# Two passes over the sorted rest, by first and by second expert, in a linear-recurrence plus top-2 mixture-of-experts layer

## The chip, the cores and the metric

The kernel runs on one core of one Trainium2 chip, in float32. The metric is the device time of one execution in microseconds (us), as the median of several runs. TensorE is called PE below, VectorE DVE, ScalarE ACT, GpSimd POOL, and SyncE SP, as in the profile.

## The reference

Tokens: 8 sequences of 1024, model width 128, 8192 tokens in all, which the kernel holds as 64 blocks of 128. Two sublayers, each with its input added and a layer norm behind it.

```python
# first: gated linear recurrence
proj = rmsnorm(x) @ W_in                   # 128 -> 3*128: gate_a, gate_r, v
h_t  = sigmoid(gate_a) * h_(t-1) + (1 - sigmoid(gate_a)) * sigmoid(gate_r) * gelu(v) * lam
x    = layernorm(x + (x + h @ W_out))
# second: 8 experts, top 2 of a softmax over x @ router_w.T
h    = einsum('td,eid->tei', x, w1)        # 128 -> 512, for an expert
y    = h[..., 256:] * silu(h[..., :256])
out  = einsum('tei,ehi,te->th', y, w2, combine)   # combine: weight of the two chosen experts, else 0
x    = layernorm(x + (x + out))
```

## The kernel before

**Stages.** The first sublayer goes through 16 groups of 512 tokens (projections, gates, a scan on DVE, the output projection). Beside it, in 6 chunks (`CHUNK_GROUPS`), the router picks each token's two experts. A token's unordered pair of experts is its class: there are 28 (`CLASSES`, listed by `PAIRS`). Each class has its own region in the DRAM tensor `sorted_rows`; POOL scatters every block's rows there, one indirect DMA a block (`scatter`, L1065). A row carries the token's 128 values, its 8 expert weights, its number, and the scale and shift of its layer norm (`ROW` = 140 words).

**Plain blocks.** As soon as chunks are scattered, whole blocks of 128 tokens of one class can be loaded in a straight DMA from SP (`load_rows`). Two stages of them, `STAGES = ((3, 5), (4, 17))`: 5 blocks after three chunks, 17 in all after four (`EARLY`). The tables of where they lie are made on DVE by the functions `e_...`. Each needs two evaluations, one per expert.

**The rest.** After all chunks the other 47 blocks (`LATE`) are gathered row by row from POOL (`gather`, L1079), in the order of classes. Such a block can hold several classes, and is evaluated for each expert that it meets. `PAIRS` is a snake, so that neighbouring classes share an expert; the number of evaluations is fixed at its bound, `EVALS = 2 * 64 + 28 - 1` = 155. The functions `l_...`, `r_...` and `late_row` (`row_i`, L1964) make the table of rows, `p_...`, `late_prefix`, `n_...`, `late_table` and `eval_tables` that of block and expert of each evaluation, and engines load their offsets from these.

**One evaluation.** ACT copies the expert's up weights into a ring of four (`copy_up`, L1412), PE multiplies (`up`, four matmuls, L1270), ACT takes silu of one half (`gate`, L1422), DVE multiplies by the other (`product`, L2033), PE multiplies down (`down`, two matmuls, L1279), DVE adds the weighted result into the block (`add_rows`, L2064, the add below). Before a block's first evaluation ACT applies the layer norm (`x1`, L1365), PE transposes the block (`turn_rows`, L1235) and ACT copies it (`copy_rows`, L1416).

**A finished block.** A block is finished after evaluation 2b+1 when plain, else 2b+28. DVE takes its statistics (`out_stats`, L2069). They are closed in batches, `OUT_BATCHES`: seven of eight blocks, then 4, 2, 1, 1. For a batch DVE computes variances (`out_sums` to `out_var`, L2083 to L2100), POOL a power (`out_root`, L1087, the root below), DVE a shift (L2105) and the result of each block (`out`, L2112) in a ring of eight (`FIN_RING`), and POOL stores each block with an indirect DMA (`store`, L1092).

**Order.** Each engine runs its instructions in the order of `TIMETABLE`, a written-out table with a tick for every part and index; `run_parts` emits them by tick, and `PART_ORDER` breaks ties. The ticks only sort. An engine works strictly in that order and waits on semaphores. A wait at the head of an engine's queue holds all behind it.

## Time and profile before

| | us |
|---|---|
| median of 3 runs | 371.65 |
| lowest, highest | 369.91, 372.13 |
| the profiled execution, its own time | 371.12 |
| its span, first to last instruction record | 367.9 |
| PE busy | 335.2 (91%) |
| DVE busy | 273.6 (74%) |
| ACT busy | 272.6 (74%) |
| POOL busy | 226.1 (61%) |

The profiled execution took 3.2 us more than its span. Busy times are of the span; those of PE include a modelled pipeline end, so that the starts of its instructions are the better measure of its pace. Times in the rows below count from the start of the span.

### The profile page before, as it was taken

To read this page: it belongs to the slowest core of one execution; us is meant where nothing else is said; L and a number is where in the kernel's file an instruction comes from. 1 tells how busy PE (TensorE), PEld (TensorE's weight loads), DVE (VectorE), ACT (ScalarE), POOL (GpSimd) and SP (SyncE) were. 2 spreads that over 40 slices of the span, in tenths; PEclk is the share of its full clock that TensorE was granted. 3 is DMA by queue.
4 is the path that set the end of the run, shared out by engine and by line. 5 is a ranking of instruction groups with operands and counts; after the bars stand their busy time and mean duration, and the time that the engine had idled before them with its cause. 6 is when DMAs were issued, how large, how long until landed. Compare 5 with 4: busy or idle time off the path is not lost.

```text
span 367.9 us, 8732 instructions
## 1 busy us (share of the span) xinstructions
PE 335.2 (91%) x2533; PEld 290.3 (79%) x2533; DVE 273.6 (74%) x995; ACT 272.6 (74%) x711; POOL 226.1 (61%) x253
## 2 busy tenths in 40 slices
PE   7988999996999899999999999999999999999900
PEld 2464666753656798999999999999999999999900
DVE  5999999988977978985666555577685767868830
ACT  1558889887899978878977889997877676666400
POOL 7223586688878577767478777737572361616870
PEclk9999999999999989999999999999999999999975
DMA  6991010110122122312011112201110010100110
GB/s 194 293 282 62 1 49 16 41 49 23 49 70 64 49 65 78 95 41 56 26 51 43 57 56 58 61 11 55 46 34 25 10 53 0 45 16 24 51 36 7
DMA packets 19213, 21.54 MB, mean 59 GB/s; under 512 B 3688, under 2 KB 15344, under 8 KB 19168
## 3 DMA queue, kind: packets, MB, share of 16 engines
q0 software_dynamic: 5600, 12.16, 10.5%
q1 hardware_dynamic: 13568, 8.83, 8.7%
q8 instruction: 22, 0.36, 0.4%
q14 instruction: 23, 0.19, 0.2%
HBM read 12.19 MB, written 8.78 MB: 57 GB/s over the span
## 4 chain that ended last, share of the span: by engine, by line
PE 58%; DVE 4%; POOL 1%; issue 1%; POOLq 0%; DVEq 0%
PE ps_h L1270 29%; PE ps_u L1279 12%; PE ps_p L1270 7%; PE ps_t L1279 7%; DVE xr L2064 1%; POOL out L1092 1%; PE ps_q L1235 1%; PE ps_x L1235 1%; DVE y L2033 1%; PE ps_q L1182 1%; PE ps_t L1235 0%; DVE fin L2112 0%; DVE state L1577 0%; POOLq L678 0%; PE ps_q L1228 0%
## 5 line engine op out<-in xcount | busy, mean ns | idle before, releaser
L1270 PE MATMUL ps_h<-rows,w_up 128*128 (+1 forms) x1008 | 134.8, 277 | 0.1
L1270 PEld LDWEIGHTS ps_h<-rows,w_up 128*128 128x128 f32 x1008 | 123.6, 193 | 1.3 <-issue 0.9
L1412 ACT COPY w_up<-w_t 128x512 f32 x155 | 95.0, 615 | 11.4 <-PE ps_h L1270 7.9
L1065 POOL DMA_INDIRECT sorted_rows<-rows,slot_i x64 | 69.0, 1078 | 21.4 <-issue 18.3
L1092 POOL DMA_INDIRECT out<-fin,xr x64 | 63.1, 985 | 28.6 <-DVE fin L2112 14.9
L1422 ACT ACTIVATE silu<-ps_h 128x256 f32<-128x256 f32 x126 | 48.1, 383 | 31.0 <-PE ps_h L1270 29.8
L2064 DVE SCALAR_TENSOR_TENSOR xr<-ps_u,xr 128x128 f32 (+1 forms) x96 | 33.6, 350 | 40.3 <-PE ps_u L1279 36.2
L1279 PE MATMUL ps_u<-w_t,y 128*128 x384 | 61.7, 284 | 1.9 <-DVE y L2033 1.5
L2033 DVE TENSOR_TENSOR y<-silu,ps_h 128x256 f32<-128x256 f32 x126 | 51.8, 412 | 6.7 <-ACT silu L1422 5.9
L1079 POOL DMA_INDIRECT xr<-sorted_rows,row_i x47 | 45.2, 961 | 16.2 <-issue 14.1
L1279 PEld LDWEIGHTS ps_u<-w_t,y 128*128 128x128 f32 x384 | 51.1, 193 | 4.4 <-issue 3.3
L1143 PE MATMUL ps_p<-x_norm_t,w_in_sb 128*128 128x512 f32 x72 | 38.8, 620 | 4.7 <-ACT value L1324 2.6
L1087 POOL TENSOR_TENSOR out_rstd<-ln_tmp,minus_half 128x8 f32<-128x8 f32 (+3 forms) x11 | 14.7, 1333 | 35.3 <-DVE ln_tmp L2100 35.2
L1279 PE MATMUL ps_t<-w_t,y 128*128 x236 | 36.1, 275 | 0.0
L2064 DVE SCALAR_TENSOR_TENSOR xr<-ps_t,xr 128x128 f32 x59 | 20.6, 349 | 15.9 <-PE ps_t L1279 15.4
L1365 ACT ACTIVATE xr<-xr 128x128 f32<-128x128 f32 x64 | 31.3, 496 | 0.0
L1279 PEld LDWEIGHTS ps_t<-w_t,y 128*128 128x128 f32 x236 | 31.1, 192 | 0.0
L1270 PE MATMUL ps_p<-rows,w_up 128*128 x232 | 30.6, 275 | 0.0
L1270 PEld LDWEIGHTS ps_p<-rows,w_up 128*128 128x128 f32 x232 | 28.2, 192 | 0.0
L1053 POOL TENSOR_TENSOR rows<-z_sum,minus_half 128x4 f32<-128x4 f32 (+1 forms) x12 | 15.8, 1319 | 19.6 <-DVE z_sum L1505 19.4
L1346 ACT ACTIVATE square<-rows,minus_mean 128x128 f32<-128x128 f32 x64 | 24.9, 396 | 0.9 <-DVE rows L1582 0.9
L1156 PEld LDWEIGHTS ps_x<-w_mix,state 128*128 128x128 f32 x96 | 13.6, 190 | 11.5 <-DVE state L1577 7.7
(217 smaller groups left out, 547.0 us busy)
## 6 DMA issues: line engine op xcount, KB each, us to landing
rows<-in_L_attn_x SPq DMA_DIRECT2D x16, 256.0 KB, 5.1
xr<-sorted_rows SPq DMA_DIRECT2D x17, 70.0 KB, 1.8
xr<-in_L_ffn_w SPq DMA_DIRECT2D x1, 1024.0 KB, 14.4
sorted_rows<-rows,slot_i POOLq DMA_INDIRECT x64, 2.4
out<-fin,xr POOLq DMA_INDIRECT x64, 2.3
xr<-sorted_rows,row_i POOLq DMA_INDIRECT x47, 2.5
w_in_raw<-in_L_attn_W_in SPq DMA_DIRECT2D x1, 192.0 KB, 2.6
w_out_raw<-in_L_attn_W_out SPq DMA_DIRECT2D x1, 64.0 KB
```

Source lines behind the costliest of these rows:

```text
L1065: gp.indirect_dma_start(sorted_rows, bass.IndirectOffsetOnAxis(ap=slot_i[:, i:i + 1], axis=0), rows_i[:, i, :], None).then_inc(scattered[k ...
L1079: gp.indirect_dma_start(xr[:].bitcast(I32)[:, b, :], None, sorted_rows, bass.IndirectOffsetOnAxis(ap=row_i[:, b:b + 1], axis=0)).then_inc( ...
L1092: gp.indirect_dma_start(out_rows, bass.IndirectOffsetOnAxis(ap=xr[:].bitcast(I32)[:, b, TOKEN_AT:TOKEN_AT + 1], axis=0), fin[:, b % FIN_RI ...
L1143: nc.tensor.matmul(ps("project", i)[:], w_in_sb[:, k * D:(k + 1) * D], x_norm_t[:, g % 2, :], start=True, stop=True).then_inc(projected, 1)
L1270: last = nc.tensor.matmul(to[:, j * P:(j + 1) * P], w_up[:, m % H_RING, j * P:(j + 1) * P], xt_flat[:, bass.ds(at, D)], start=True, stop=True)
L1279: last = nc.tensor.matmul(ps("down", m)[:, 0:D], y[:, m % H_RING, j * P:(j + 1) * P], w_t[:, bass.ds(at + (2 * INTER + j * D), D)], start= ...
L1346: last = nc.scalar.activation(square[:, j, :], z[:, i, 0:D], ACT.Square, bias=minus_mean[:, 1, i:i + 1], scale=ROOT_D, accum_out=z_sum[:, ...
L1365: nc.scalar.activation(xr[:, b, 0:D], xr[:, b, 0:D], ACT.Identity, bias=xr[:, b, SHIFT_AT:SHIFT_AT + 1], scale=xr[:, b, SCALE_AT:SCALE_AT ...
L1412: nc.scalar.copy(w_up[:, m % H_RING, :], w_t[:, bass.ds(at, 2 * INTER)]).then_inc(w_up_ready, 1)
L1422: nc.scalar.activation(silu[:, m % H_RING, :], ps("up", m)[:, 0:INTER], ACT.Silu).then_inc(silu_ready, 1)
L2033: nc.vector.tensor_tensor(y[:, m % H_RING, :], silu[:, m % H_RING, :], ps("up", m)[:, INTER:2 * INTER], ALU.mult).then_inc(y_ready, 1)
L2064: nc.vector.scalar_tensor_tensor(x1_rows, ps("down", m)[:, 0:D], weight, x1_rows, ALU.mult, ALU.add).then_inc(added, 1)
```

## The change

- A third stage of plain blocks after the last chunk, `(6, 37)`: 37 plain blocks, and 27 in the rest. `LOAD_RING` goes from 4 to 8.
- The rest is evaluated in two passes. `PAIRS` is now in plain order of the first expert. Pass 1 goes over the 27 gathered blocks by first expert, at most 27 + 6 = 33 evaluations. The sums are kept beside the rows (`SUM_AT`, rows now 268 words), and POOL scatters each block into a new DRAM tensor `second_rows` in the order of the second expert (`put_back`). SP loads the 27 blocks back when all have landed (`load_back`), ACT applies the layer norm again to the row's values, PE turns them again, and pass 2 does the second expert, again in 33 evaluations.
- So there are 2 * 37 + 2 * 33 = 140 evaluations instead of 155, and 91 turns and `x1` instead of 64. The order is: 17 plain blocks (`AHEAD`), pass 1, 20 plain blocks (`BETWEEN`), pass 2. The sequence of finished blocks, by which the batches and the stores go, is the 37 plain blocks and then the 27 of pass 2 (`done_of`). Block n of pass 2 is finished after evaluation n+6 of its 33.
- DVE gets the tables of the third stage, of the second order (`s_...`), of the moves (`m_...`, `moves`) and a split of the weights (`w_...`, `split`), so that pass 1 uses a row's weight of its first expert and pass 2 the other.
- The `TIMETABLE` is written anew for all parts. What its rows do at two places is below.

```diff
-PAIRS = [(e, f) for e in range(E) for f in (range(e + 1, E) if e % 2 == 0 else range(E - 1, e, -1))]
+PAIRS = [(e, f) for e in range(E) for f in range(e + 1, E)]
-STAGES = ((3, 5), (4, 17))
+STAGES = ((3, 5), (4, 17), (6, 37))
-EVALS = 2 * TILES + CLASSES - 1
-LATE_EVALS = EVALS - 2 * EARLY
+AHEAD = STAGE_FIRST[-2]
+BETWEEN = 20
+PASS_EVALS = LATE + E - 2
+EVALS = 2 * EARLY + 2 * PASS_EVALS
+SUM_AT = ROW
+SUM_ROW = SUM_AT + D
-LOAD_RING = 4
+LOAD_RING = 8
+SPLIT = 4
-TABLE_STEP = 16
+TABLE_STEP = 19
...
+    "put_back": (
+        4014, 4041, 4068, 4095, 4122, 4149, 4405, 4432, 4459, 4486, 4513, 4540, 4567, 4594, 4621, 4648, 4675,
...
+def done_of(n):
+
+    first = AHEAD + BETWEEN
+    return (0, n) if n < first else (2, n - first) if n < first + LATE else (0, n - LATE)
...
+    second_rows = nc.dram_tensor("second_rows", [LATE * P, SUM_ROW], I32, kind="Internal").ap()
...
-        def last_eval(b):
+        def last_eval(n):
+
+            kind, b = done_of(n)
+            return last_of_pass(2, b) if kind else eval_no_of(0, 2 * b + 1)
+
+        def last_of_pass(kind, n):
+
+            return eval_no_of(kind, min(n + E - 2, PASS_EVALS - 1))
 
-            return 2 * b + 1 if b < EARLY else 2 * b + 2 + CLASSES - 2
+        def visit_of_eval(m):
 
-        def xt_of_eval(m):
+            kind, i = eval_of(m)
+            return visit_no(kind, min(i, LATE - 1) if kind else i // 2)
...
+            def load_back(b):
+
+                n = done_no(2, b)
+                sp_once.wait_ge(moved, 16 * LATE)
+                sp_once.wait_ge(x1_ready, visit_no(*done_of(n - LOAD_RING)) + 1)
+                sp.dma_start(late[:].bitcast(I32)[:, b, :], second_rows[b * P:(b + 1) * P, :]
+                             ).then_inc(early_loaded[n % LOAD_RING], 16)
...
+            def put_back(n):
+
+                gp_once.wait_ge(moves_known, 1 if n < FIRST_GATHERS else 2 + (n - FIRST_GATHERS) // TABLE_STEP)
+                gp_once.wait_ge(added, last_of_pass(1, n) + 1)
+                gp_once.wait_ge(weights_split, n // SPLIT + 1)
+                gp.indirect_dma_start(second_rows, bass.IndirectOffsetOnAxis(ap=move_i[:, n:n + 1], axis=0),
+                                      late[:].bitcast(I32)[:, n, :], None).then_inc(moved, 16)
...
+            def split(q):
+
+
+                b = slice(q * SPLIT, min((q + 1) * SPLIT, LATE))
+                for n in range(b.start, b.stop):
+                    dve_once.wait_ge(xr_ready[n % GATHER_RING], 16 * (n // GATHER_RING + 1))
+                after("w_mask", 0)
+                rest = late[:, b, WEIGHT_AT:WEIGHT_AT + E]
+                step("split", q, nc.vector.tensor_tensor(first_w[:, b, 1:1 + E], rest, is_first[:, b, :], ALU.mult))
+                after("split", q)
+                nc.vector.tensor_tensor(rest, rest, first_w[:, b, 1:1 + E], ALU.subtract).then_inc(weights_split, 1)
```

**POOL, middle of the program.** Names: `xr<-sorted_rows` (now `late<-sorted_rows`) is a gather, `out<-fin` a store, `out_rstd<-ln_tmp` an `out_root`, `second_rows<-late` a `put_back`; x with a number counts equal rows. Before, from the first gathers to the last:

```order
L1079 DMA xr<-sorted_rows,row_i 128x140 x14
L1087 TENSOR_TENSOR out_rstd<-ln_tmp,minus_half 128x8
L1079 DMA xr<-sorted_rows,row_i 128x140
L1092 DMA out<-fin,xr 8192x128 x8
L1087 TENSOR_TENSOR out_rstd<-ln_tmp,minus_half 128x8
L1079 DMA xr<-sorted_rows,row_i 128x140 x5
L1092 DMA out<-fin,xr 8192x128 x8
L1079 DMA xr<-sorted_rows,row_i 128x140 x22
```

Now, the same place, up to the stores that follow the last `put_back`:

```order
L1254 DMA late<-sorted_rows,row_i 128x140 x14
L1270 TENSOR_TENSOR out_rstd<-ln_tmp,minus_half 128x8
L1254 DMA late<-sorted_rows,row_i 128x140 x4
L1270 TENSOR_TENSOR out_rstd<-ln_tmp,minus_half 128x8
L1275 DMA out<-fin,xr 8192x128
L1254 DMA late<-sorted_rows,row_i 128x140 x9
L1263 DMA second_rows<-late,move_i 3456x268 x6
L1275 DMA out<-fin,xr 8192x128 x9
L1263 DMA second_rows<-late,move_i 3456x268 x21
L1275 DMA out<-fin,xr 8192x128 x2
```

The 27 moves stand where gathers stood, and the stores of the first blocks are spread among them.

**POOL, end of the program.** Before, the last two batches of eight and what follows:

```order
L1087 TENSOR_TENSOR out_rstd<-ln_tmp,minus_half 128x8
L1092 DMA out<-fin,xr 8192x128 x8
L1087 TENSOR_TENSOR out_rstd<-ln_tmp,minus_half 128x8
L1092 DMA out<-fin,xr 8192x128 x7
L1087 TENSOR_TENSOR out_rstd<-ln_tmp,minus_half 128x4
L1092 DMA out<-fin,xr 8192x128 x4
L1087 TENSOR_TENSOR out_rstd<-ln_tmp,minus_half 128x2
L1092 DMA out<-fin,xr 8192x128
L1087 TENSOR_TENSOR out_rstd<-ln_tmp,minus_half 128x1 x2
L1092 DMA out<-fin,xr 8192x128 x4
```

Now, from the root of blocks 40 to 47 in the sequence of finished blocks. Ahead of these rows stand the root of blocks 32 to 39, five stores of plain blocks and two of pass 2:

```order
L1270 TENSOR_TENSOR out_rstd<-ln_tmp,minus_half 128x8
L1275 DMA out<-fin,late 8192x128 x8
L1270 TENSOR_TENSOR out_rstd<-ln_tmp,minus_half 128x8
L1275 DMA out<-fin,late 8192x128 x4
L1270 TENSOR_TENSOR out_rstd<-ln_tmp,minus_half 128x4
L1275 DMA out<-fin,late 8192x128
L1270 TENSOR_TENSOR out_rstd<-ln_tmp,minus_half 128x2
L1275 DMA out<-fin,late 8192x128 x2
L1270 TENSOR_TENSOR out_rstd<-ln_tmp,minus_half 128x1
L1275 DMA out<-fin,late 8192x128
L1270 TENSOR_TENSOR out_rstd<-ln_tmp,minus_half 128x1
L1275 DMA out<-fin,late 8192x128 x9
```

The roots now stand further ahead of the stores of their blocks: when the last root is taken, nine stores are still to come, where before there were four.

**DVE, end of the program.** `y<-silu` is `product`, `xr<-ps_` (now `late<-ps_`) an add, `out_bn<-` statistics, `fin<-` the result of a block; ISA and TENSOR_LOAD rows are reads of the offset tables. Before:

```order
L2105 SCALAR_TENSOR_TENSOR out_shift<-ln_tmp,out_rstd 128x4
L2033 TENSOR_TENSOR y<-silu,ps_p 128x256
L2112 TENSOR_SCALAR fin<-xr,out_rstd,out_shift 128x128 x2
L919 TENSOR_LOAD dve_table
L2064 ISA
L2064 SCALAR_TENSOR_TENSOR xr<-ps_u,xr 128x128
L2033 TENSOR_TENSOR y<-silu,ps_h 128x256
L2112 TENSOR_SCALAR fin<-xr,out_rstd,out_shift 128x128
L2069 BN_STATS out_bn<-xr 128x6
L2064 ISA
L2064 SCALAR_TENSOR_TENSOR xr<-ps_t,xr 128x128
```

Now, at about the same distance from the end:

```order
L1056 TENSOR_LOAD dve_table
L2368 ISA
L2368 SCALAR_TENSOR_TENSOR late<-ps_t,late 128x128
L2373 BN_STATS out_bn<-late 128x6
L2368 ISA
L2368 SCALAR_TENSOR_TENSOR late<-ps_u,late 128x128
L2331 TENSOR_TENSOR y<-silu,ps_h 128x256
L2373 BN_STATS out_bn<-late 128x6
L2409 SCALAR_TENSOR_TENSOR out_shift<-ln_tmp,out_rstd 128x8
L2331 TENSOR_TENSOR y<-silu,ps_h 128x256
L2416 TENSOR_SCALAR fin<-late,out_rstd,out_shift 128x128 x6
```

Between two products there now stand the statistics of two blocks and, behind the shift of a batch, six results in a row, the sixth of which needs the store of the block eight before it to have landed.

## Rows read from the trace of the kernel before

**Rows 1.** The page: busy time of each engine, and the chain that ended last by engine.

```profile
PE 335.2 (91%) x2533; PEld 290.3 (79%) x2533; DVE 273.6 (74%) x995; ACT 272.6 (74%) x711; POOL 226.1 (61%) x253
...
PE 58%; DVE 4%; POOL 1%; issue 1%; POOLq 0%; DVEq 0%
```

**Rows 2.** Windows from:to: length, busy us (and instructions) of each engine, granted PE clock, DMA.

```profile
20.00:60.00 40.00, 37.28 (x206) 25.23 (x206) 39.92 (x145) 32.52 (x99) 20.02 (x15) 1.00 0.27 83
...
114.00:178.00 64.00, 62.16 (x493) 57.18 (x492) 51.09 (x187) 55.01 (x146) 46.49 (x47) 0.97 0.21 61
188.00:306.00 118.00, 118.00 (x1054) 117.61 (x1054) 75.67 (x254) 94.94 (x241) 73.26 (x73) 1.00 0.14 42
306.00:350.00 44.00, 43.34 (x387) 43.11 (x386) 34.92 (x133) 27.27 (x61) 23.00 (x22) 1.00 0.09 29
```

**Rows 3.** Timeline of PE: start, us busy, line; 225 to 227 us.

```profile
225.33 0.61 PE L1279 MATMUL ps_t<-w_t,y 128*128 x4
...
226.67 0.61 PE L1279 MATMUL ps_u<-w_t,y 128*128 x4
227.12 0.27 PE L1235 MATMUL ps_q<-ident,xr 128*128 128x128 f32 x1
227.23 1.06 PE L1270 MATMUL ps_p<-rows,w_up 128*128 x8
```

**Rows 4.** Timeline of DVE: adds 1, 22, 37, 91, 116 and 155.

```profile
125.59 0.35 DVE L2064 SCALAR_TENSOR_TENSOR xr<-ps_u,xr 128x128 f32<-128x128 f32 x1 [0.24 <-issue]
...
165.03 0.35 DVE L2064 SCALAR_TENSOR_TENSOR xr<-ps_u,xr 128x128 f32<-128x128 f32 x1 [0.42 <-PE ps_u L1279]
...
188.38 0.35 DVE L2064 SCALAR_TENSOR_TENSOR xr<-ps_u,xr 128x128 f32 x1 [0.36 <-PE ps_u L1279]
...
263.85 0.35 DVE L2064 SCALAR_TENSOR_TENSOR xr<-ps_u,xr 128x128 f32 x1 [0.66 <-PE ps_u L1279]
...
299.08 0.35 DVE L2064 SCALAR_TENSOR_TENSOR xr<-ps_t,xr 128x128 f32 x1 [0.46 <-PE ps_t L1279]
...
351.07 0.35 DVE L2064 SCALAR_TENSOR_TENSOR xr<-ps_u,xr 128x128 f32 x1 [0.62 <-PE ps_u L1279]
```

**Rows 5.** Timeline of POOL: roots and stores.

```profile
192.74 0.97 POOL L1092 DMA_INDIRECT out<-fin,xr  x1 [0.30 <-issue]
...
195.59 1.02 POOL L1079 DMA_INDIRECT xr<-sorted_rows,row_i  x1 [0.19 <-issue]
...
266.31 1.67 POOL L1087 TENSOR_TENSOR out_rstd<-ln_tmp,minus_half 128x8 f32<-128x8 f32 x1 [2.95 <-DVE ln_tmp L2100]
...
269.04 1.11 POOL L1092 DMA_INDIRECT out<-fin,xr  x1 [1.06 <-DVE fin L2112]
...
278.12 0.97 POOL L1092 DMA_INDIRECT out<-fin,xr  x1 [0.30 <-issue]
...
342.92 0.97 POOL L1092 DMA_INDIRECT out<-fin,xr  x1 [0.30 <-issue]
...
345.15 1.02 POOL L1092 DMA_INDIRECT out<-fin,xr  x1 [0.20 <-issue]
...
357.61 0.95 POOL L1092 DMA_INDIRECT out<-fin,xr  x1 [0.30 <-issue]
```

**Rows 6.** Groups of DVE by form: count | busy us, mean ns of one | idle before.

```profile
L1954 DVE TENSOR_TENSOR ended<-ended,jump 128x448 f32<-128x448 f32 x2 | 1.2, 608 | 0.0
...
L2010 DVE TENSOR_TENSOR eval_hot<-eval_no,eval_of 47x992 bf16<-47x992 f32 x1 | 1.2, 1178 | 0.0
...
L1886 DVE TENSOR_SCALAR used<-used 128x28 f32<-128x28 f32 x2 | 0.3, 170 | 0.0
```

**Rows 7.** All 64 stores, line L1092: ns min/median/max, first and last start.

```profile
L1092 POOL DMA_INDIRECT out<-fin,xr x64: 954/970/1115, 183.5 to 357.6; - x64
```

**Rows 8.** The page, DMA issues: count, KB each, median us from issue to landing.

```profile
xr<-sorted_rows SPq DMA_DIRECT2D x17, 70.0 KB, 1.8
...
sorted_rows<-rows,slot_i POOLq DMA_INDIRECT x64, 2.4
```

694 lines of the change are left out of this document (451 added, 243 removed), and 185 rows, old and new, of the table TIMETABLE.

## The prediction

> **What bounds the kernel now.** I read the page's busy times first, then windows by stage, then timelines of PE, DVE and POOL at the end. PE is busy 91% of the span and holds 58% of the chain that ended last, all other engines together 5% [rows 1]. By stage: up to 60 us DVE is full (39.92 of 40 us). From 114 to 178 us, where the first sublayer ends and the first 30 or so evaluations run, PE has 62.16 of 64 us by its modelled ends and DVE 51.09, so DVE has 12.9 us free. From 188 to 306 us PE has no gap, at full clock [rows 2]. There one evaluation costs 1.34 us of PE (two downs start 225.33 and 226.67), and one turn 0.11 us (227.12 to 227.23) [rows 3]. The end is another matter: the last add starts at 351.07 [rows 4], the last store at 357.61 [rows 5]. POOL issues stores one by one, one each 1.27 us (0.97 busy and 0.30 of issue, as in most of its rows); from 269.04 to 278.12, seven steps with a slow first one, it is 1.30, and I take 1.28 [rows 5]. In the last stretch from 306 us POOL is still only half busy, 23.0 of 44 us [rows 2].
>
> **What goes.** 15 evaluations, 15 x 1.34 = 20.1 us of PE [rows 3]. 27 turns come, 27 x 0.11 = 3.0 us. If nothing else moved, the last add would be 17.1 us earlier. The question is what stands between that and the last store.
>
> **What DVE gets before pass 1.** The order of DVE's parts gives the additions. Their prices by form [rows 6]: 0.17 us for 28 elements, 0.61 for 448, 1.18 for 992; I read sizes between off these.
> - Third stage: three operations of 560 elements at 0.73 and 16 small ones at 0.18, 5.1 us.
> - Second order, two of 784 at 0.96, and the step table, two of 756 at 0.93: 3.8 us.
> - Moves: 224 and 532 elements, twice each, 2 x (0.37 + 0.70) = 2.1 us. The split of weights, 14 small and a mask, 2.9 us. Small ones and doubled lanes, 1.6 us.
> - Less: the row table has 27 instead of 47 blocks (three operations a block set, 5.8 to 3.2 us), the evaluation table 576 instead of 992 elements: together -3.1 us.
>
> The sum is 12.4 us, against 12.9 us free from 114 to 178 us [rows 2]. So it costs between nothing and 12.4 us. Most is not in the way of an evaluation that is due, but the sublayer's scans and the adds stand in the same queue. I take 3.0 us, nearer to the lower end, because DVE's free time is spread over the whole stretch. Before 60 us DVE gets one comparison of 784 elements and some four small ones, 0.96 + 4 x 0.15 = 1.5 us, on a full engine [rows 2, 6]; all of that counts. So the 37th add comes 4.5 us later, at 188.38 + 4.5 = 192.9 [rows 4].
>
> **To the batch that opens the tail.** POOL's order shows the root of blocks 32 to 39 of the finished sequence ahead of the tail printed above. Block 39 is the third of pass 2. It is finished with evaluation 34 + 33 + 40 + 9 = the 116th. Before, the 37th to the 116th add took 299.08 - 188.38 = 110.7 us [rows 4]. In the same stretch PE's order has 56 turns where it had 37: 19 x 0.11 = 2.1 us. ACT gets 19 more layer norms and copies there and was busy 94.94 of 118 us [rows 2]; it would be full only if each pair took 1.2 us, and PE's work covers it below that, so I price it at nothing. The 116th add is then at 192.9 + 112.8 = 305.7. From a batch's last add to its root it was 266.31 - 263.85 = 2.5 us [rows 4, 5]. In pass 2 every evaluation finishes a block, and DVE has statistics and results at every one; it was at 34.92 of 44 us at the end before [rows 2]. I add 0.5 us for that. The root starts at 308.7.
>
> **The tail on POOL.** From that root on POOL has 32 stores and six further roots, without a pause, since it is slower than what feeds it: eight blocks take it 8 x 1.28 + 1.6 = 11.8 us, and PE 8 x 1.45 = 11.6 us with turns and DVE's load.
> - Root to first store: 269.04 - 266.31 = 2.7 us. Then 31 x 1.28 = 39.7 us.
> - A root of eight between two stores adds 195.59 - 192.74 - 1.28 = 1.6 us, twice; one of four adds 345.15 - 342.92 - 1.28 = 0.95 us; those of two, one and one I take at 0.6 each, 1.8 us [rows 5].
>
> The sum is 2.7 + 39.7 + 3.2 + 0.95 + 1.8 = 48.3 us. The last store starts at 308.7 + 48.3 = 357.0, where it started at 357.61. That is 0.6 us earlier, and the rest behind the last store is the same. By the profiled execution, 371.12 - 0.6 = 370.5 us; the median of the runs, 371.65, lies 0.5 above that execution. The last add would be near 340 us, some 11 us earlier than before, and PE idle from there. The gain is taken by a queue that had room before: pass 2 finishes 27 blocks one after the other, and 25 stores are left for after its third block.
>
> **The way between the passes.** POOL: before, the row table was early and the gathers waited for the scatters. Now the table comes on DVE behind the 21st add, so about 165.03 + 3 = 168 us [rows 4]. Behind it POOL has 27 gathers, 27 moves, 10 stores and two roots: 64 x 1.28 + 2 x 1.6 = 85 us, so the last move is at about 253. It lands in 2.4 us if twice the size costs nothing, in 4.8 if it costs double; the load back takes 1.8 to 3.6 [rows 8]. The first row is back between 257 and 262 us. ACT asks for it with its 92nd weight copy, at about 265 us. So this is hidden, with 3 to 8 us to spare. A store or scatter costs POOL the same with 512 and 560 bytes a row [rows 5]; nothing shows 1072 bytes. Bounds for a move: 0 and 1 us more than a store; I take 0.
>
> The Trainium skill, page "DMA: Bandwidth & Descriptors", section "Anatomy of one DMA — SWDGE (gpsimd) path", says that such a DMA costs about 2.0 us and its bytes at 436 GB/s. By that a move of 137 KB lands in an estimated 2.3 us, and the margin is the larger one. The 2.4 us for 70 KB here agree [rows 8].
>
> **Rivals.**
> 1. *DVE's additions are hidden.* They fall into the 12.9 us free and the new table is as good in the first half as the old one. For: nobody waits for most of them. Against: DVE is full to 60 us. The root starts 4.5 us sooner: 370.5 - 4.5 = 366.0 us. Chance 0.20.
> 2. *PE's saving reaches the end.* The last add is 17.1 - 4.5 = 12.6 us earlier and the stores keep up: 371.1 - 12.6 = 358.5 us. Against: 32 stores cannot start before the 116th add. Chance 0.02.
> 3. *DVE delays pass 1 (slower).* Its row table stands behind the third stage and the second order in one queue, and the first gather waits for the table. The parts `split` also make DVE itself wait for gathers that POOL issues only every 1.27 us or so: if the table is late, the adds queued behind a split are late, and PE with them. Up to 12.4 - 3.0 = 9.4 us more: 379.9 us; half of it, 375.2, is what I would expect here. It decides once the 37th add comes later than 196.5 us. Chance 0.15.
> 4. *Stores slow down beside a busier DVE (slower).* The longest store took 1.115 us, the median 0.97 [rows 7]. If all 32 took the longest time: 32 x 0.145 = 4.6 us, 375.1 us. For: twice as many DVE operations stand beside each store. Against: the median of 64, most of them beside evaluations, is 0.97. Chance 0.08.
> 5. *Moves cost 1 us more each (slower).* POOL is 27 us later at the end of the moves, less the margin of 8: ACT stands still before its 92nd copy, and all behind it shifts by 19 us, 389 us. Chance 0.05.
>
> The Trainium skill, page "SBUF — State Buffer", section "Who interferes with whom", says that a DVE instruction in a two-port mode and GpSimd exclude each other for a whole instruction, and counts `tensor_scalar` from SBUF to SBUF among those that can. The results `fin` are of that kind, and in the tail each store has one beside it, so this speaks for rival 4. The store's narrow spread here does not bear out a full block.
>
> **How the numbers follow.** The forecast, 370.5 us, has a chance of 0.50; its own range is 367.5 to 374. Rivals 1 and 3 are taken in: 365 to 379, which leaves out rivals 2 and 5 and the far ends of 1 and 3. A measurement of this kernel can tell about 1%, 3.7 us, from no change. Faster by more than that: rivals 1 and 2, and a little of the forecast's own range, 0.24. Slower: rivals 3 to 5, less the near half of 3 and 4, plus a little of the forecast, 0.25. Within 1%: 0.51.
>
> **What would show it.** Right: last add near 340 us, PE idle behind it, and POOL without waits from a root near 309 us on, stores 1.28 us apart, the last one near 357. The chain that ended last holds some 13% POOL instead of 1% [rows 1]. The 37th add near 193. Wrong: POOL waits for DVE's variances between those stores (then pass 2 is slower than I count); DVE waiting at `split` or at `fin` for its ring; ACT waiting for a load of `late` before pass 2; moves much longer than 1 us; or a root of blocks 32 to 39 before 305 us, which is rival 1.

## The result and the profile after

The changed kernel took 373.28 us (median of 20 runs, 371.2 to 375.26), the kernel before 370.58 us on the same chip (20 runs, 368.81 to 373.04). The ratio is 1.0057, interval 1.0035 to 1.0079: about 0.6 per cent, 2.1 us, slower. I had forecast 370.5 us and no difference that can be told. The profiled execution took 373.03 us with a span of 371.3.

The page of the changed kernel: busy time of each engine, and the chain that ended last by engine, to be held against [rows 1].

```profile
PE 323.8 (87%) x2383; PEld 275.9 (74%) x2383; DVE 275.2 (74%) x1016; ACT 272.4 (73%) x735; POOL 236.3 (64%) x266
...
PE 55%; POOL 11%; DVE 10%; issue 8%; ACT 4%; DMA 1%; POOLq 0%; DVEq 0%; ACTq 0%
```

PE does 11.4 us less, and POOL's part of the chain went from 1 to 11 per cent: the end moved to POOL, as forecast. The windows of [rows 2], and one more:

```profile
20.00:60.00 40.00, 37.38 (x206) 25.08 (x205) 39.73 (x142) 32.61 (x100) 18.37 (x13) 1.00 0.26 76
60.00:114.00 54.00, 48.04 (x258) 32.71 (x256) 45.88 (x177) 43.46 (x115) 40.91 (x33) 0.91 0.10 34
114.00:178.00 64.00, 59.19 (x452) 50.48 (x451) 54.26 (x193) 53.13 (x147) 43.84 (x41) 1.00 0.26 70
188.00:306.00 118.00, 117.68 (x1035) 116.10 (x1036) 73.94 (x256) 105.54 (x287) 77.90 (x78) 1.00 0.34 100
306.00:350.00 44.00, 36.87 (x314) 35.89 (x312) 36.87 (x159) 22.64 (x56) 29.63 (x29) 0.93 0.10 34
```

Two lines carry news. From 60 to 114 us the granted clock is 0.91; I had not asked for that stretch of the kernel before, where it was 1.00. From 114 to 178 us PE does 59.19 us instead of 62.16. The middle, 188 to 306 us, is still PE's without a gap.

DVE's adds number 1, 16, 37, 116 and 140 (the last), as [rows 4]:

```profile
133.92 0.34 DVE L2368 SCALAR_TENSOR_TENSOR xr<-ps_u,xr 128x128 f32<-128x128 f32 x1
...
160.32 0.35 DVE L2368 SCALAR_TENSOR_TENSOR xr<-ps_u,xr 128x128 f32<-128x128 f32 x1 [0.23 <-PE ps_u L1463]
...
196.12 0.35 DVE L2368 SCALAR_TENSOR_TENSOR late<-ps_u,first_w,late 128x128 f32 x1 [0.34 <-PE ps_u L1463]
...
309.89 0.35 DVE L2368 SCALAR_TENSOR_TENSOR late<-ps_t,late 128x128 f32 x1 [0.46 <-PE ps_t L1463]
...
346.29 0.35 DVE L2368 SCALAR_TENSOR_TENSOR late<-ps_t,late 128x128 f32 x1 [0.50 <-PE ps_t L1463]
```

The first add is 8.3 us later than before, the 37th 7.7 us and the 116th 10.8 us; of the 3.1 us that came between these two, the forecast had 2.1 for turns. POOL at the end, as [rows 5]:

```profile
297.72 0.96 POOL L1275 DMA_INDIRECT out<-fin,xr  x1 [0.31 <-issue]
312.53 1.67 POOL L1270 TENSOR_TENSOR out_rstd<-ln_tmp,minus_half 128x8 f32<-128x8 f32 x1 [13.85 <-DVE ln_tmp L2404]
315.18 1.03 POOL L1275 DMA_INDIRECT out<-fin,xr  x1 [0.98 <-DVE fin L2416]
316.52 0.96 POOL L1275 DMA_INDIRECT out<-fin,xr  x1 [0.30 <-issue]
...
361.35 0.96 POOL L1275 DMA_INDIRECT out<-fin,late  x1 [0.30 <-issue]
```

POOL stands 13.85 us, runs the root of blocks 32 to 39 at 312.53, and then works 48.8 us to the last store, with only two waits for DVE of more than 0.4 us (0.98 and 0.55). That is the tail of the forecast (48.3 us), 3.8 us later than I put it. So the question for the experiments was twofold: is it really this tail that sets the end, and where does the delay ahead of it come from?

### The profile page after: what moved, and what is told of

The parts are those of the page before. It is cut to its first block, busy times and chain, and to the rows that moved or that the text cites. A ratio compares the mean times of both kernels' runs of the same rounds, so it can differ in the third digit from the quotient of the medians.

```text
span 371.3 us, 8464 instructions
## 1 busy us (share of the span) xinstructions
PE 323.8 (87%) x2383; PEld 275.9 (74%) x2383; DVE 275.2 (74%) x1016; ACT 272.4 (73%) x735; POOL 236.3 (64%) x266
## 4 chain that ended last, share of the span: by engine, by line
PE 55%; POOL 11%; DVE 10%; issue 8%; ACT 4%; DMA 1%; POOLq 0%; DVEq 0%; ACTq 0%
PE ps_h L1454 25%; PE ps_u L1463 10%; PE ps_t L1463 6%; POOL sorted_rows L1241 6%; PE ps_p L1454 6%; PE ps_p L1326 2%; POOL out L1275 2%; POOL rms_inv L1221 1%; PE ps_q L1418 1%; PE ps_x L1418 1%; PE ps_x L1339 1%; DVE u L1750 1%; DMA late<-sorted_rows,row_i 1%; ACT square L1530 1%; PE ps_q L1365 1%
## 5 line engine op out<-in xcount | busy, mean ns | idle before, releaser
L1454 PE MATMUL ps_h<-rows,w_up 128*128 128x128 f32 (+1 forms) x912 | 121.8, 277 | 0.6 <-ACT w_up L1599 0.2
L1454 PEld LDWEIGHTS ps_h<-rows,w_up 128*128 128x128 f32 x912 | 110.9, 192 | 2.9 <-issue 2.4
L1599 ACT COPY w_up<-w_t 128x512 f32 x140 | 85.6, 618 | 7.2 <-PE ps_h L1454 4.4
L1275 POOL DMA_INDIRECT out<-fin,xr x37 | 35.8, 967 | 12.9 <-issue 8.6
L1254 POOL DMA_INDIRECT late<-sorted_rows,row_i x27 | 26.3, 973 | 15.3 <-issue 7.5
L1463 PE MATMUL ps_t<-w_t,y 128*128 x208 | 32.6, 280 | 0.2 <-DVE late L2368 0.2
L1275 POOL DMA_INDIRECT out<-fin,late x27 | 26.4, 980 | 7.6 <-issue 5.4
L1263 POOL DMA_INDIRECT second_rows<-late,move_i x27 | 26.0, 962 | 8.2 <-issue 6.1
L2368 DVE SCALAR_TENSOR_TENSOR xr<-ps_u,xr 128x128 f32<-128x128 f32 x54 | 18.8, 349 | 14.7 <-PE ps_u L1463 14.2
L1454 PE MATMUL ps_p<-rows,w_up 128*128 (+1 forms) x208 | 27.5, 276 | 0.0
L1551 ACT ACTIVATE late<-late 128x128 f32<-128x128 f32 x54 | 25.5, 496 | 0.3 <-DMA late<-sorted_rows,row_i 0.3
```

Source lines behind the costliest of these rows:

```text
L1254: gp.indirect_dma_start(late[:].bitcast(I32)[:, n, 0:ROW], None, sorted_rows, bass.IndirectOffsetOnAxis(ap=row_i[:, n:n + 1], axis=0)).the ...
L1263: gp.indirect_dma_start(second_rows, bass.IndirectOffsetOnAxis(ap=move_i[:, n:n + 1], axis=0), late[:].bitcast(I32)[:, n, :], None).then_i ...
L1275: gp.indirect_dma_start(out_rows, bass.IndirectOffsetOnAxis(ap=token_of(b), axis=0), fin[:, b % FIN_RING, :], None).then_inc(out_stored[b ...
L1454: last = nc.tensor.matmul(to[:, j * P:(j + 1) * P], w_up[:, m % H_RING, j * P:(j + 1) * P], xt_flat[:, bass.ds(at, D)], start=True, stop=True)
L1463: last = nc.tensor.matmul(ps("down", m)[:, 0:D], y[:, m % H_RING, j * P:(j + 1) * P], w_t[:, bass.ds(at + (2 * INTER + j * D), D)], start= ...
L1551: nc.scalar.activation(x1_of(kind, b), row[:, 0:D], ACT.Identity, bias=row[:, SHIFT_AT:SHIFT_AT + 1], scale=row[:, SCALE_AT:SCALE_AT + 1]) ...
```

## The experiments

"The start" below is everything up to about the tenth early evaluation: the first sublayer, the routing, the scatters. `TIMETABLE` sets the order only, and its numbers are no times. Times in per cent and us against the changed kernel are differences of two ratios to the kernel before.

### The tail

**Small batches.** Five of the 32 stores of the tail belong to plain blocks that are done long before; they wait because their batch of eight holds three blocks of the second pass.

```diff
-OUT_BATCHES = (..., (24, 32), (32, 40), (40, 48), (48, 56), (56, 60), (60, 62), (62, 63), (63, 64))
+OUT_BATCHES = (..., (24, 32), (32, 37), (37, 39), (39, 42), (42, 46), (46, 50), (50, 54), (54, 58), (58, 61), (61, 63), (63, 64))
```

> Only the end is changed: behind the first 32 results the batches are of 5 (the five plain blocks alone), 2, 3, 4, 4, 4, 4, 3, 2 and 1 blocks instead of 8, 8, 8, 4, 2, 1 and 1, and the roots and stores go out as soon as a batch is there. It costs 3 roots more on POOL (about 1.2 us each with the issue) and some 21 small operations of 0.16 us on DVE. Theory: the end is set by POOL's run of 32 stores, which opens with the root of blocks 32 to 39 (312.5 us) after 13.9 us of waiting, while the work of TensorE ends at 347. Five of the 32 stores then lie inside that wait, and the end comes 5 x 1.27 = 6.4 us earlier less the roots: -3 to -7 us, about 368 us. Rival (the end is fed by the adds of the second pass through DVE, POOL only looks busy): each later root still waits for its batch, -1 to +1 us, with the waits of POOL for DVE moved to the later roots. Second rival (DVE has no room for 21 more operations there): +1 to +3 us.

Measured: 1.0031 of the kernel before (0.9999 to 1.0063), so about 1 us less than the changed kernel. That is less than I expected, and the two intervals overlap. **Four plain blocks last** was the other way to open the tail earlier:

```diff
-BETWEEN = 20
+BETWEEN = 16
```

> 16 plain blocks instead of 20 lie between the passes; the last four plain blocks are evaluated behind the second pass, so the second pass starts 8 evaluations earlier and the batch of blocks 32 to 39 holds one plain block and seven of the second pass. Nothing else is changed in kind or number. Theory (the end is set by POOL's run of stores from that root on): the root that opens the run needs add number 107 instead of 115 or so, some 4 to 8 adds of 1.34 us earlier, and no more work is there: -4 to -8 us, about 367 us, with PE's end unchanged near 347. Rival (adds and POOL run in step to the end, so that the end is the last add plus a constant): 0 +- 1 us, with POOL waiting for DVE at the last roots, since the last eight evaluations give only four blocks.

Measured: 1.0091 (1.0058 to 1.0124), slower than the kernel before, and no faster than the changed kernel. The root of blocks 32 to 39 came at 309.28 us, 3.2 us earlier, and still the last store came at 363.01. The timeline of POOL shows why, here for the small batches:

```profile
329.42 1.04 POOL L1270 TENSOR_TENSOR out_rstd<-ln_tmp,minus_half 128x4 f32<-128x4 f32 x1
331.47 1.03 POOL L1275 DMA_INDIRECT out<-fin,late  x1 [1.00 <-DVE fin L2416]
332.80 0.96 POOL L1275 DMA_INDIRECT out<-fin,late  x1 [0.30 <-issue]
```

I had written each root behind the last store of the batch before. A root is answered by DVE's shift and first scaled rows, and for that microsecond POOL has nothing to do. There are nine such waits in the tail of the one, from the root of blocks 37 and 38 on, and seven in that of the other. The changed kernel has its roots one store ahead, so that this store covers the answer; after its opening root it has no such wait. My second rival in the first text (no room on DVE) is not what the rows show. Both edits again, with each root moved ahead of that store, and DVE's shift and results of the batch moved along with it. In the table, for one batch of four, the root stood between its neighbouring stores so, and so now (one store more stands behind the root):

```diff
-"out_root": ..., 6320, ...
-"store": ..., 6221, 6246, 6271, 6296, 6358, ...
+"out_root": ..., 6301, ...
+"store": ..., 6226, 6251, 6276, 6326, 6351, ...
```

> The small batches of the first run again (5, 2, 3, 4, 4, 4, 4, 3, 2, 1), but on POOL each root is issued ahead of the last store of the batch before it, as the kernel before and the changed one have it. In the first run the root stood behind that store, and POOL then waited 0.87 to 1.08 us for DVE's shift and first scaled rows after nine roots (9 x 0.95 = 8.5 us), which ate what the earlier stores had given. Theory (POOL's run of stores sets the end, and only that wait hid it): 6 to 8 us less than the first run's tail of 48.7 us from the root of blocks 37 and 38, so -4 to -7 us against the changed kernel, about 367 us. Rival (the adds of the second pass feed the tail): the last roots wait for their batches, and the gain stays within -0 to -2 us.

> 16 blocks between the passes and four plain blocks at the end, as in the second run, with each root of the tail ahead of the last store of the batch before it. In the second run the root of blocks 32 to 39 came 3.2 us earlier than in the changed kernel but the tail took 53.7 us instead of 48.8, since seven roots were followed by a bare wait of about a microsecond. Theory (POOL's run of stores): root at 309 to 310 us and a tail of 48 to 49 us, end -3 to -4 us, about 369 us. Rival (fed by the adds): 0 +- 1 us.

Measured: the small batches 0.9926 (0.9895 to 0.9956), 4 us less than the first attempt and 4.8 us less than the changed kernel; the four blocks last 0.9999 (0.9963 to 1.0035), 3.4 us less than its first attempt and 2 us less than the changed kernel. The tail from the root of blocks 37 and 38 took 44.7 us (309.71 to 354.41) instead of 48.7; that is 4.0, not the 6 to 8 I had named, since some waits for scaled rows stay:

```profile
313.80 0.89 POOL L1270 TENSOR_TENSOR out_rstd<-ln_tmp,minus_half 128x3 f32<-128x3 f32 x1
316.02 1.03 POOL L1275 DMA_INDIRECT out<-fin,late  x1 [1.33 <-DVE fin L2416]
...
354.41 0.95 POOL L1275 DMA_INDIRECT out<-fin,late  x1 [0.30 <-issue]
```

The last add was at 343.97 us in this profile, in the changed kernel at 346.29, so a part of the earlier end is not the tail's. The other pair has no such part: its last add was at 346.16 and then at 346.20 us, its last store at 363.01 and then at 357.95. Both pairs say the same: with the same work on PE and DVE, the end moves with POOL's run of stores. That the tail sets the end is shown.

### The start

**The old order of the start**, with the three one-time operations of the change (1.4 us of DVE work at 19.4 to 20.9 us) moved behind it. Of the table:

```diff
 "scan": (
-    281, 425, 578, 726, 869, 935, 1096, 1216, 1380, 1481, 1596, 1879, 2020, 2148, 2278, 2431
+    272, 399, 565, 654, 904, 977, 1080, 1275, 1352, 1471, 1591, 1815, 1996, 2148, 2272, 2419
 "second_order": (
-    323,
+    2860,
```

> The changed kernel with the order of the kernel before for everything up to about the tenth early evaluation (first sublayer, routing, scatters, weights, first early evaluations, and the warm-up matmuls); what comes later keeps the new order. The three new operations on DVE that stood at 19 to 21 us (the 128x784 comparison, the difference of expert numbers, the three lane corrections) are moved behind it. Theory (the loss lies in the order of the first sublayer and in nothing that the change must have): the first add comes back from 133.9 to 125.6 to 127 us, the granted clock at 95 to 115 us goes back to 1.00, and since the stretch from there to the end is a fixed length the end follows: -5 to -8 us, about 367 us. Rival A (the loss is the price of the added work, wherever it stands): first add at 131 to 134, -2 to +1 us. Rival B (the later parts eat what the start gives: the tables of stage two and of the passes on DVE at 114 to 188 us): first add at 126, but the 37th add no earlier than 191 and the end -0 to -3 us.

> As the run before it in this call, but the three new one-time operations on DVE (some 1.5 us of work) stay where the changed kernel has them, at 19 to 21 us, in the old order of the first sublayer. It prices what I forecast at +1.5 us. Theory (a full engine up to 60 us passes them on): the first add 1 to 2 us later than in that run, and the end +1 to +1.5 us against it. Rival (a wait elsewhere takes them up): the first add and the end within 0.5 us of that run.

Measured: 0.9959 (0.993 to 0.9987), 3.6 us less than the changed kernel; with the three operations back in front, 1.0012 (0.999 to 1.0034). So the start, order and operations together, holds more than the whole loss of 2.1 us. The order alone makes 1.7 us of it, and the operations, in the old order, 2.0 us, where I had forecast 1.5. In either step the two intervals only just do not touch. But the first add came at 129.09 us and not at 126, and the 37th at 194.17: rival B had its share. In both profiles the clock had fallen. The first pairs with such a fall (timeline of PE, the kernel with the old start):

```profile
9.74 0.63 PE L1317 MATMUL ps_t<-ident,x_norm 128*128 128x128 f32 x4 [2.29 <-DVE x_norm L1733]
10.21 0.38 PE L1304 MATMUL ps_u<-ones 128*128 128x512 bf16 x1
11.14 1.43 PE L1326 MATMUL ps_p<-x_norm_t,w_in_sb 128*128 128x512 f32 x2 [0.55 <-ACT x_norm_t L1487]
12.36 1.91 PE L1326 MATMUL ps_h<-x_norm_t,w_in_sb 128*128 128x512 f32 x2
```

and in the changed kernel, where they are not slowed:

```profile
9.88 0.63 PE L1317 MATMUL ps_t<-ident,x_norm 128*128 128x128 f32 x4 [1.96 <-DVE x_norm L1733]
...
11.27 1.10 PE L1326 MATMUL ps_p<-x_norm_t,w_in_sb 128*128 128x512 f32 x2 [0.55 <-ACT x_norm_t L1487]
12.21 1.02 PE L1326 MATMUL ps_h<-x_norm_t,w_in_sb 128*128 128x512 f32 x2
```

**More idle matmuls** where TensorE pauses, in the changed kernel (shown) and in the one with the old start (eight at the start too, and seven ahead of a later pair):

```diff
-WARM_UP = 20
+WARM_UP = 28
 "warm": (
-    ..., 1737, 1746, 1767, ...
+    ..., 1737, 1746, 1747, 1748, 1749, 1750, 1751, 1752, 1753, 1754, 1755, 1756, 1767, ...
```

> The changed kernel with 18 idle 128x512 matmuls more: eight at the start (28 instead of 20) and ten in front of the transpose at which TensorE waited 2.51 us for x_norm at 91 to 93.5 us (10 x 0.24 us fills that wait). No work of the kernel changes. Theory (a good part of the loss is the clock: the granted clock is 0.69 at 95 to 100, 0.50 at 105 to 110 and 0.83 at 110 to 115 us where it was 1.00 before, and these falls follow pauses of TensorE): the pairs of 128x512 at 94 to 112 us take 1.1 instead of 1.7 to 1.9 us, the first add comes 1.5 to 3 us earlier, and the end -1 to -3 us. Rival (DVE sets the pace there, TensorE has room for the slow clock): the clock goes back to 1.00, the first add stays within 0.5 us, and so does the end. Second rival (the fall at 105 us has another cause): the clock at 95 us is 1.00 and at 105 us still 0.5; -0 to -1 us.

> The old order of the start with the three one-time operations late, and idle matmuls more: 28 instead of 20 at the start (TensorE waited 2.29 us before its first transpose, and its first three pairs then took 1.43, 1.91 and 1.58 us instead of 1.10, 1.02 and 1.12) and seven in front of the pair that waited 2.04 us at 91 us (clock 0.87 and 0.79 behind it). Theory (the 3.5 us by which that kernel's first add was still late, 129.1 against 125.6, are two falls of the clock of 1.9 and 1.5 us): first scan at 16.0, first add at 125.5 to 126.5, end -2.5 to -3.5 us against that run, about 367 us. Rival (they are the added operations of the start): first scan at 17.5 to 18, first add 128 to 129, end within 1 us of it.

Measured: 1.0041 (1.0009 to 1.0074) and 0.9959 (0.9931 to 0.9987): nothing gained in either. The falls did not stay away, they came elsewhere: in the changed kernel at 15 to 25 and at 120 us instead of three at 95 to 115, and the first add came no earlier (134.95 us). At 90 to 115 us the clock was now 1.00, and the 14th scan came 96.4 us after the first one instead of 98.9. Then ACT stood 3.15 us for the load of the first plain block, TensorE behind it, and the clock fell there (timelines of ACT and of PE, the changed kernel with the idle matmuls):

```profile
119.75 0.49 ACT L1551 ACTIVATE xr<-xr 128x128 f32<-128x128 f32 x1 [3.15 <-DMA xr<-sorted_rows]
...
120.30 0.34 PE L1418 MATMUL ps_t<-ident,xr 128*128 128x128 f32 x1 [2.55 <-ACT xr L1551]
```

SP issued that load 100.7 us after the first scan, in the changed kernel 99.2 and in the kernel before 91.9 us. So the new order has a second limit behind the clock, the plain blocks that come late, and what the filled pause gave was lost there.

**The three operations alone**, moved in the new order:

> The changed kernel, with nothing else moved than the three one-time operations (the 128x784 comparison, the difference of expert numbers, three lane corrections, 1.4 us of DVE work), from 19.4 to 20.9 us to about 150 us. In the old order of the start the same move gained 0.5 per cent. Theory (DVE has no idle time up to 60 us, so what is put there comes out one for one, in either order): the first add 1.4 us earlier counted from the first scan (116.5 in the mean of six profiles with this start), the end -0.5 to -2 us. Rival (the new order was made around them and loses more elsewhere): first add from first scan 116 to 117, end 0 +- 0.5 us.

Measured: 1.0082 (1.0053 to 1.0112); its interval overlaps that of the changed kernel (1.0035 to 1.0079), so nothing is gained, and the theory failed. ACT stood 3.14 us for the first plain block here too, and the clock fell to 0.50 at 120 to 125 us, ahead of the last scans.

**The kernel before, again**, to see how far its own profile moves:

> The kernel before, once more, for a second profile of it. I compare milestones of single profiles, and the clock falls at other places from one to the next; this tells how far its own milestones move. If the order of the start and not chance makes the changed kernel late, the first scan is at 15.5 to 17 us, the first add at 125 to 127 us and the 16th at 155 to 157.5 us. If they spread as widely as those of the changed kernel (132.1 to 135.4 us for the first add in six profiles with its start), some of the 8.3 us between the two first profiles was chance.

Its first scan was 1.6 us later than in its first profile, and everything behind it as well (first add 127.19): TensorE stood 2.85 us before its first transpose instead of 1.54, and the clock was 0.66 from 10 to 15 us. Counted from the first scan the two profiles agree to 0.1 us. That is how all profiles are to be compared. The table gives for all seventeen, worked out from the timelines and from windows of 5 us: the first scan; the clock's loss from 15 to 125 us and from 125 to 160 us, as the sum of 5 us x (1 - granted clock); the last scan and the 16th add, both from the first scan on; the 16th to the 37th add.

```
                                  first   clock lost      last    16th    16th to
                                  scan    15-125 125-160  scan    add     37th add
before                            15.97   0.0    1.7      107.77  139.76  32.65
before again                      17.57   0.0    1.7      107.78  139.83  32.57
old start, roots ahead            16.33   0.0    1.7      107.77  140.27  35.65
  and moves' tables late          18.11   0.0    1.7      107.75  140.22  35.50
  and four last                   17.89   0.0    1.7      107.78  140.28  35.55
  and 23 idle matmuls             16.43   0.0    1.7      107.77  140.20  35.45
old start                         17.91   1.8    0.0      109.34  140.56  35.70
old start, roots ahead, tables 2x 18.03   1.7    0.0      109.35  142.22  37.18
old start, 28 idle matmuls        16.32   3.4    0.0      110.65  141.35  35.46
old start, operations early       17.94   3.4    0.0      112.71  142.07  35.62
small batches, roots ahead        17.03   3.4    0.0      111.67  141.39  36.31
four last, roots ahead            18.96   5.2    0.0      112.13  141.91  35.45
small batches                     18.87   5.2    0.0      113.07  142.71  35.72
changed kernel                    17.33   5.2    0.0      113.16  142.99  35.80
four last                         17.11   6.8    0.0      114.11  143.93  35.67
changed, 18 idle matmuls more     17.15   3.4    0.0      114.38  144.15  35.60
changed, operations late          16.80   4.4    0.7      115.85  146.85  35.49
```

The last scan goes with the clock in most of the table. Six profiles with the old order have no loss ahead of the last scan, and it lies at 107.75 to 107.78 in all of them. Two more with the same order of the first sublayer lost 1.7 and 1.8 us of clock, and their last scan is 1.6 us later. Five kernels (from "small batches, roots ahead" to "four last") have the changed start unaltered, and their last scans lie between 111.67 and 114.11 as their clock lost 3.4 to 6.8. By these rows a microsecond of lost clock costs 0.7 to 0.9 us, and of the changed kernel's 5.4 us some 0.7 to 1.7 are left without it.

The last two rows do not fit. They have the new order too and lost 3.4 and 5.1 us, and their last scans are at 114.38 and 115.85. By the same price 3.5 to 4.5 us of lateness are left there without the clock. They are the two in which ACT stood for the first plain block. Their clock fell early, which their second scan shows with 0.8 to 0.9 us, and was then full for almost 80 us up to the 12th scan. That scan came 83.1 and 83.0 us after the first one, in the kernel before at 77.8: over 4 us late without a fall to account for them. So how much of the new start's cost is the clock and how much its order is not settled. That the start as a whole costs it is shown by the runs.

The first scan itself is a part of it: in profiles without a fall at 10 us it came at 15.97 to 16.43 us with the old order and at 16.80 to 17.33 with the new one, in the mean 0.8 us later.

The rows of the changed kernel from 90 to 115 us (windows):

```profile
90.00:95.00 5.00, 2.49 (x12) 1.22 (x11) 4.78 (x28) 4.55 (x9) 5.00 (x4) 0.96 0.00 0
95.00:100.00 5.00, 5.00 (x19) 2.79 (x18) 4.91 (x20) 3.58 (x6) 3.67 (x4) 0.69 0.04 14
100.00:105.00 5.00, 4.58 (x36) 3.80 (x35) 4.76 (x20) 4.33 (x9) 4.09 (x4) 0.99 0.17 53
105.00:110.00 5.00, 5.00 (x18) 3.63 (x18) 4.23 (x15) 3.53 (x13) 4.08 (x4) 0.50 0.15 48
110.00:115.00 5.00, 4.78 (x19) 2.79 (x19) 1.15 (x3) 2.73 (x8) 3.78 (x5) 0.83 0.17 53
```

and what stood ahead of them and in them (timeline of PE):

```profile
93.49 0.66 PE L1317 MATMUL ps_t<-ident,x_norm 128*128 128x128 f32 x4 [2.51 <-DVE x_norm L1733]
...
94.42 1.68 PE L1326 MATMUL ps_p<-x_norm_t,w_in_sb 128*128 128x512 f32 x2
...
96.78 1.74 PE L1326 MATMUL ps_p<-x_norm_t,w_in_sb 128*128 128x512 f32 x2
...
105.16 1.92 PE L1326 MATMUL ps_p<-x_norm_t,w_in_sb 128*128 128x512 f32 x2
```

A pair takes 1.7 to 1.9 us there. In the kernel before, at the same place:

```profile
92.98 1.10 PE L1143 MATMUL ps_p<-x_norm_t,w_in_sb 128*128 128x512 f32 x2
```

In the window from 105 us the clock is at its lower level, 1.2 GHz, throughout.

### The stretch up to the 37th add

The last column of the table: 32.6 us in both profiles of the kernel before, 35.45 to 35.8 in nearly all others, with either start. Two runs ask what this is, one that takes table work away from there, one that does the largest of it twice. Both stand on the kernel with the old start and the roots ahead:

> The changed kernel with the two edits that gained, together: the old order of the start with the three one-time operations late (alone -1.0 per cent against the changed kernel), and the small batches with each root ahead of the last store of the batch before (alone -1.3 per cent). Theory (the start moves everything behind it, the tail's length is another matter, so they add up): 0.983 of the kernel before, about 364 us, with the root of blocks 37 and 38 at 307 to 308 us and the last store at 351 to 352. Rival (TensorE's end, 342 to 343 us, then sets it): no more than 366 us.

> As the run before it in this call, but the ten small DVE operations' worth of tables that only the moves need (2.5 us of work in five operations a pair, at 182 to 185 us in the changed kernel) stand some 12 to 15 us later, behind the first evaluations of the first pass. Theory (DVE is short of room between the 16th and the 37th add, where 21 adds took 35.8 us instead of 32.7, and my forecast of +3.0 us stood for this): the 16th to the 37th add takes 1 to 2.5 us less, and the end is 1 to 2 us earlier. Rival (the 3.1 us come from the tables further ahead, at 158 to 180 us, or from the waits of TensorE there): within 0.5 us. Second rival (they are as much in the way later): the 37th add earlier, the 60th not.

```diff
+                mark(nc.vector.tensor_tensor(part_2, not_behind[:], for_each(count[:, 0, :], CLASSES), ALU.mult))
+                after_marks()
                 step("s_parts", 0, nc.vector.tensor_tensor(part_2, not_behind[:], for_each(count[:, 0, :], CLASSES), ALU.mult))
```

and so for `s_ends`, `w_steps` and `w_first`.

> The kernel with the old start and the roots ahead, with the four large table operations that the passes brought (two of 128x784 and two of 128x756, 0.95 us each, at 155 to 179 us) done twice; the second writes the same values again. 3.8 us of DVE work are added and nothing else. It asks what the 3.1 us are that the 16th to the 37th add takes longer than before (35.7 for 32.7), which I had forecast at +3.0. Theory (DVE is the short engine there, TensorE waits for its products and adds, and table work comes out one for one): the 16th to the 37th add +3 to +3.8 us, and the last store as much later. Rival (the tables lie in DVE's waits, and the 3.1 us come from TensorE's or ACT's new order there): 0 to +1 us.

Measured: the base 0.981 (0.9778 to 0.9842); the moves' tables later 0.9784 (0.9759 to 0.9809), the same within the intervals, with 35.50 for 35.65 us; the four operations twice 0.993 (0.9902 to 0.9957), 4.5 us more than the base in the ratio. The base itself bears out that the two edits add up: 0.983 was expected. The profile with the operations done twice is best held against that of the kernel with the old start alone, whose clock fell at the same place: its 16th add is 1.66 us later (142.22 for 140.56), since the first two of the four stand ahead of that add, and the stretch behind it is 1.48 us longer. So 3.1 of the 3.8 us of table work came through up to the 37th add, nearly one for one, as the theory had it, though half of it ahead of the stretch that I had named. (A part of the 4.5 us in the ratio can be the clock, which fell once more in this profile than in the base's.) The 2.5 us of tables that were moved stood late in the stretch, at 162 to 167 us from the first scan; out of it, they gave back 0.15 us. So table work early in the stretch costs time and table work late in it hardly any. PE waits for DVE at single places ahead of that (timeline of PE, the base):

```profile
152.55 0.71 PE L1463 MATMUL ps_u<-w_t,y 128*128 x4 [1.22 <-DVE xr L2368]
...
158.26 0.71 PE L1463 MATMUL ps_u<-w_t,y 128*128 x4 [0.73 <-DVE y L2331]
```

The four large tables can by this explain about half of the 3.1 us, and as much again ahead of the 16th add. No run takes them away, and what the other half is, the smaller tables or the new order, is not shown.

### A version that beats both

The parts put together, with the batches that the expectation names:

> As the run before it, with 16 blocks between the passes, four plain blocks behind the second pass, and batches of 3, 3, 4, 4, 4, 4, 4, 3, 1, 1, 1 behind the first 32 blocks. Theory (once the start and the roots are right, POOL's run of stores is what is left, and it opens 8 evaluations earlier): another -2 to -5 us, about 360 us, with the last add (341 to 343 us) plus 6 to 8 us as the next limit. Rival (the second pass's first blocks come no earlier, since their moves and loads set them): 0 to -1 us, with waits of ACT for the loads near 270 us.

> The best kernel so far (old start, late tables for the moves, four plain blocks last, small batches) with 23 instead of 20 idle matmuls at the start. Eight more had taken the pause of 2 to 3 us before the first transpose away, but the clock then fell at 20 us instead of at 10. Theory (the pause is what the fall follows, and a shorter one of about 1.5 us as in the first profile of the kernel before has none): granted clock 1.00 at 10 to 30 us, first scan at 16.0 to 16.6 instead of 17.9, the median 1 to 1.5 us lower. Rival (the clock falls once in the first 30 us whatever stands there, sooner or later): a fall at 10 or at 20 us, first add from the start within 0.5 us of 127.5, end 0 +- 0.5 us.

Measured: 0.9726 (0.9689 to 0.9762), 361.91 us median, and with 23 idle matmuls 0.9747 (0.9723 to 0.9771), 361.48 us. The four blocks last, with their batches, gave 1.6 us by the medians and 2.2 by the ratios on top of the same kernel without them, at the lower end of what I expected; the last add was at 345.14 us and the last store at 350.96, so that the end now follows TensorE's by 5.8 us, near the 6 to 8 that I had named as the next limit. The three idle matmuls did what the theory said to the profile (pause 1.40 us, clock 1.00 from 10 to 15 us, first scan 16.43) and nothing that can be measured to the runs.

## Why the prediction was right or wrong

By its own steps, for the profiled execution:

- **The 37th add, forecast 192.9, was at 196.12.** This is the step that failed, and in it the term of the first part: "Before 60 us DVE gets ... 1.5 us, on a full engine; all of that counts". It prices the added work alone and takes the rewritten order of the start for free, without a reason; only rival 1 names it, and says that it costs nothing. At the 16th add the changed kernel was 4.6 us late: 1.4 up to the first scan, of which 0.8 go with the new order and the rest is chance (17.57 in the second profile of the kernel before, 15.97 in its first), and 3.2 from there on. The runs say it without single profiles: the old order back is worth 1.7 us, the three operations moved as well 2.0 more; in the new order that move gave nothing. Within the 3.2 us the clock has a part, 2.5 to 3.2 us if its 5.2 us of loss instead of 1.7 are priced at 0.7 to 0.9, but the two profiles that do not fit leave the split between clock and order open. I had the windows of 20 to 60 and of 114 to 178 us, and skipped 60 to 114, where nothing was added.
- **The additions of 114 to 178 us, forecast +3.0, cost +3.1** (35.80 for 32.65 us between the 16th and the 37th add). The size was right, and that is partly luck: 3.0 was a choice between 0 and 12.4, not worked out. The doubled tables bear out half of it.
- **The 37th to the 116th add, forecast 112.8, took 113.8 us.** ACT was busy 105.54 of 118 us and not in the way.
- **The root of blocks 32 to 39, forecast 3.0 us behind that add, came 2.64 us behind it**, at 312.53 instead of 308.7. The 3.8 us are the sums above. The 37th to the 116th add makes 1.0 of them, and no run asks why.
- **The tail, forecast 48.3, took 48.8 us**, and POOL had 11 per cent of the chain where I had said some 13. Stores were 1.26 to 1.27 us apart. The last add was at 346.29 instead of near 340, since the 24 adds behind the 116th took 1.52 us each; it did not matter.
- **"The rest behind the last store is the same" was off by 1.8 us, in the change's favour.** The last store started 4.35 us later than forecast, the profiled execution took only 2.5 us more. It took 1.7 us more than its span, that of the kernel before 3.2; other runs agree (1.7 to 1.8 us in all 20 of the changed kernel, 2.0 to 3.9 in 25 of the kernel before). What lies there the traces do not show. So the time came nearer to the forecast than the steps did.
- **The way between the passes was hidden.** The last move was issued at 255.86 us (forecast 253), and SP issued the first load back at 258.5, so that twice the bytes did not double the landing time of 2.4 us. ACT's layer norms of these blocks waited 0.3 us for gathers and nothing for the loads back. A move cost POOL 0.96 us, as a store did, though its rows have 1072 bytes: rival 5 is out.

```profile
L1263 POOL DMA_INDIRECT second_rows<-late,move_i x27 | 26.0, 962 | 8.2 <-issue 6.1
...
L1551 ACT ACTIVATE late<-late 128x128 f32<-128x128 f32 x54 | 25.5, 496 | 0.3 <-DMA late<-sorted_rows,row_i 0.3
```

- **Rival 3** comes nearest, by its sign and by its mark, which the 37th add missed by 0.4 us (196.12 for 196.5), but not by its mechanism: the first gather came at 172.5 us, 1.1 behind DVE's row table, and the adds behind it kept their pace. **Rival 4**: the stores of the second pass took 958 ns in the median and 1067 at most, no more than before [rows 7]. The rule of the Trainium skill (page "SBUF — State Buffer", section "Who interferes with whom") could have made them longer; no store here shows a blocked instruction. What did wait was DVE: nine of its 64 results took 0.43 to 0.60 us instead of 0.34, and each of them ended 0.02 to 0.08 us behind the store beside it. Fifteen others lay wholly within a store and nearly all took 0.34.

```profile
L1275 POOL DMA_INDIRECT out<-fin,xr x37: 954/958/1058, 198.9 to 320.3; - x37
L1275 POOL DMA_INDIRECT out<-fin,late x27: 954/958/1067, 321.6 to 361.3; - x27
```

So where did 17.1 us of TensorE's work go? The last add came 4.8 us earlier. Of the other 12.3 us, 4.6 went into the start (about half a microsecond of it chance), 3.1 into the stretch to the 37th add, 1.0 into the middle, and the rest into the slower adds of the tail. Of the 4.8 us that were left nothing reached the end, because POOL's tail opened only with the 116th add.

## What to carry to other kernels

Before work is saved on the busiest engine, look for the queue that ends the kernel and for the instruction that opens its last run: here smaller batches, with five finished blocks out of the way of a batch of eight and the roots one store ahead, gave 4.8 us where fifteen evaluations fewer had given none. Issue an instruction that another engine must answer one step ahead, so that a piece of other work covers the answer. And compare single profiles from a milestone behind the first loads, together with the granted clock of every stretch, since the first alone moved ours by 1.6 us in one and the same kernel, and the change was worth 2.1. Then look at the profiles that do not fit: here they showed a limit, the late loads, that the fitting ones hid.
